# Stacked projections, a reordered GCN product, 12 squares kept by a later stage and wider last norms in a fused four-layer graph network

### Which function is being tuned?

```python
def hops(x):                       # L0, tanh hops, W[k] is 128 x 64
    for k in range(2):
        x = tanh(concatenate([adj @ x, x], axis=1) @ W[k])
    return x
def gcn(x):                        # L1
    deg = adj.sum(axis=0) + 1.0
    dinv = rsqrt(deg)
    z = dinv[:, None] * (x @ Wg)
    return relu(dinv[:, None] * (adj.T @ z + z) + b)
def cheb(x):                       # L2
    t = [x, adj @ x]
    t += [2.0 * (adj @ t[-1]) - t[-2]]
    t += [2.0 * (adj @ t[-1]) - t[-2]]
    return sum(t[k] @ weight[k] for k in range(4))
def gat(x): ...                    # L3, attention over the edges of adj, relu
x = layernorm(x + hops(x)); x = layernorm(x + gcn(x))
x = layernorm(x + cheb(x)); x = layernorm(x + gat(x))
```

### What does the change do?

Four parts change together. (1) In the two hop stages, ACT copies the two 64-partition halves of the sum bank apart, DVE adds them and the far part, the transposed own rows go to the other 64 partitions of the same tile, and one product with a 128 x 64 stack of both weights replaces two or three products per block; the first Chebyshev term's own projection (`filter0`) is folded into the stacked product in the same way, and the transpose and the projection of y3 take two blocks at once. (2) The GCN product is formed as ((adj + I).T @ (dinv * y1)) @ Wg: DVE adds the identity to the diagonal blocks in SBUF, and the transposes of y1 and the projections to z fall away. (3) For 12 squares above the diagonal in rows 0 to 3 the first stage stores nothing; the second stage loads them from `adj`, transposes them and stores them, and the transposed product reads the same loaded square instead of loading it again. (4) The last norms take groups of 8, 8, 8, 4, 2 and 2 blocks instead of eight of 4.

```diff
-WIDE = 4
+WIDE = 8
+LAST_NORMS = [range(0, 8), range(8, 16), range(16, 24), range(24, 28), range(28, 30), range(30, 32)]
...
 def is_early(i, k):
-    return True
+    return i > 3 or (k - i) % 2 == 0
...
-ROWS_AFTER, Z_AFTER, PULL_AFTER = 1, 1, 2
-FLIP_AFTER = {7: 4, 6: 4, 5: 4, 4: 4, 3: 4, 2: 6, 1: 7}
+ROWS_AFTER = 2
+PULL_AFTER = {6: 7, 7: 6, 5: 6, 4: 5, 3: 6, 2: 6, 1: 7}
...
-SUMMED_NO = {key: n for n, key in enumerate(s for s in SUMS if s[0] in (CHEB1, CHEB2) or s[0] == CHEB3 and s[1])}
+SUMMED_NO = {key: n for n, key in enumerate(s for s in SUMS if s[0] != CHEB3 or s[1])}
...
-        x0 = y1 = y2 = y3 = vectors[:, :, 0, :]
+        x0 = y1 = y2 = vectors[:, :, 0, :]
...
+        def y3_of(blocks):
+            pairs = vectors[:, blocks, :, :].rearrange("p (c h) s f -> p c h s f", h=2)
+            return pairs[:, :, 0, 0:2, :]
...
-            for i in range(PANELS):
-                sp.wait_ge(out_ready, i + 1)
-                sp.dma_start(rows_of(out_rows, i), rows_of(normed_out, i)).then_inc(out_stored, 16)
-            sp.wait_ge(out_stored, 16 * PANELS)
+            for n, blocks in enumerate(LAST_NORMS):
+                rows = slice(blocks[0], blocks[-1] + 1)
+                sp.wait_ge(out_ready, n + 1)
+                sp.dma_start(out_rows[:, rows, :], normed_out[:, rows, :]).then_inc(out_stored, 16)
+            sp.wait_ge(out_stored, 16 * len(LAST_NORMS))
...
-            for b in range(BLOCKS):
-                pool.indirect_dma_start(attended[:, b, :], None, feats_dram[:, :],
-                                        bass.IndirectOffsetOnAxis(neighbour_u[:, b:b + 1], 0))\
-                    .then_inc(gathered[b // PB], 16)
+            for n, blocks in enumerate(LAST_NORMS):
+                for b in blocks:
+                    pool.indirect_dma_start(attended[:, b, :], None, feats_dram[:, :],
+                                            bass.IndirectOffsetOnAxis(neighbour_u[:, b:b + 1], 0))\
+                        .then_inc(gathered[n], 16)
...
-                pe.wait_ge(rows_taken, ROWS_NO["z", i] + 1)
+                pe.wait_ge(z_ready, ROW_ORDER[HOP2].index(i) + 1)
+                pe.wait_ge(diagonal_raised, ROW_ORDER[HOP2].index(i) + 1)
...
-                pe.wait_ge(near_taken, NEAR_NO[HOP1, i] + 1)
-                terms = [(flip_x_of(("x0", i)), upper(W_H1X)), (sums_of(HOP1, i), stack[:, S_H1A, :])]
-                if i:
-                    pe.wait_ge(far_taken, FAR_NO[HOP1, i] + 1)
-                    terms.append((low[:, i, :], upper(W_H1A)))
-                project(F, terms)
+                pe.wait_ge(summed, SUMMED_NO[HOP1, i] + 1)
+                project(F, [(sums_of(HOP1, i), stack[:, S_H1, :])])
...
-                        if i:
-                            hop1_rows(i - 1)
+                    if at == 1 and i:
+                        hop1_rows(i - 1)
...
-                pe.wait_ge(near_taken, NEAR_NO[HOP2, i] + 1)
-                terms = [(flip_x_of(("x1", i)), upper(W_H2X)), (sums_of(HOP2, i), stack[:, S_H2A, :])]
-                if i:
-                    terms.append((low[:, i, :], lower(W_H2A)))
-                project(F, terms)
-            def flip_y1(i):
-                pe.wait_ge(y1_ready, ROW_ORDER[HOP2].index(i) + 1)
-                flip(("y1", i), y1, i)
-            def z_rows(i):
-                next_rows(("z", i))
-                pe.wait_ge(flip_taken, FLIP_NO["y1", i] + 1)
-                project(F, [(flip_y_of(("y1", i)), upper(W_GCN))])
+                pe.wait_ge(summed, SUMMED_NO[HOP2, i] + 1)
+                project(F, [(sums_of(HOP2, i), stack[:, S_H2, :])])
...
-                    project(F, [(pulled_acc[:, k // 2, :], ident[:, F * (k % 2):F * (k % 2) + F])])
+                    project(F, [(pulled_acc[:, k // 2, :], wb[:, W_GCN, F * (k % 2):F * (k % 2) + F])])
                 else:
                     pe.wait_ge(pull_joined, PANELS - 1 - k)
-                    project(F, [(pulled_sums[:, k % CUTS, :], stack[:, S_ONE, :])])
+                    project(F, [(pulled_sums[:, k % CUTS, :], stack[:, S_GCN, :])])
...
-            def filter0(i):
-                next_rows(("f0", i))
-                pe.wait_ge(flip_taken, FLIP_NO["y2", i] + 1)
-                project(F, [(flip_x_of(("y2", i)), upper(W_C0))])
...
-                project(P, [(sums_of(CHEB1, i), stack_wide[:, 0, :])])
+                project(P, [(sums_of(CHEB1, i), stack_wide[:, S_ODD if i % 2 else S_EVEN, :])])
...
-                flip(("y3", i), y3, i)
+                next_flip(("y3", i))
+                for c in range(PB // 2):
+                    two = vectors[:, i * PB + 2 * c, 0:2, :].rearrange("p h f -> p (h f)")
+                    ins = pe.transpose(pe_flip[:, c * P:(c + 1) * P], two, ident[:, :])
+                ins.then_inc(flip_filled, 1)
...
-                project(F + 2 * H, [(flip_y_of(("y3", i)), gat_w[:, :])])
+                for b in range(PB):
+                    c = b // 2
+                    ins = pe.matmul(pe_rows[:, b, 0:F + 2 * H], flip_y_of(("y3", i))[:, c * P:(c + 1) * P],
+                                    gat_w[:, b % 2, :], start=True, stop=True)
+                ins.then_inc(rows_filled, 1)
...
+            def take_halves(stage, i):
+                half = sum_side(stage, i)
+                act.wait_ge(multiplied, LAST_OF[stage, i, False] + 1)
+                await_sums(act, stage, i)
+                act.activation(half_of(stage, i)[half, :], pe_near[F:P, :], ACT.Copy).then_inc(halved, 1)
+                act.activation(sums_of(stage, i)[half, :], pe_near[0:F, :], ACT.Copy).then_inc(near_taken, 1)
...
+            def take_flip(name, i):
+                stage = FLIP_STAGE[name]
+                half = flip_side(stage, i)
+                act.wait_ge(flip_filled, FLIP_NO[name, i] + 1)
+                await_sums(act, stage, i)
+                act.activation(sums_of(stage, i)[half, :], pe_flip[0:F, :], ACT.Copy).then_inc(flip_taken, 1)
...
-                for s, w in ((S_H1A, W_H1A), (S_H2A, W_H2A), (S_C3, W_C3)):
-                    mark(dve.tensor_tensor(stack[:, s, :], wb[:, w, 0:F], wb[:, w, F:2 * F], ALU.add))
+                for s, up, down in ((S_H1, W_H1A, W_H1X), (S_H2, W_H2X, W_H2A), (S_GCN, W_GCN, W_GCN), (S_C3, W_C3, W_C3)):
...
+            def add_halves(stage, i):
+                half = sum_side(stage, i)
+                to = sums_of(stage, i)[half, :]
+                dve.wait_ge(halved, SUM_NO[stage, i] + 1)
+                dve.wait_ge(near_taken, NEAR_NO[stage, i] + 1)
+                ins = dve.tensor_tensor(to, to, half_of(stage, i)[half, :], ALU.add)
+                if i:
+                    link(ins)
+                    dve.wait_ge(far_taken, FAR_NO[HOP1, i] + 1)
+                    ins = dve.tensor_tensor(to, to, low[half, i, :], ALU.add)
+                ins.then_inc(summed, 1)
...
+                dve.wait_ge(y1_ready, n + 1)
+                dve.tensor_tensor(rows_of(z, i), rows_of(y1, i), wide(dinv[:, of_panel(i)], PB), ALU.mult)\
+                    .then_inc(z_ready, 1)
...
+            def raise_diagonal(i):
+                square = (PULL if is_early(i, i) else HOP2, i, i)
+                dve.wait_ge(loaded[SLOT[square]], 16 * LOADS[square])
+                if square in TURN_NO:
+                    dve.wait_ge(turned, PB * TURN_NO[square] + PB)
+                start = SLOT[square] * TILE
+                own = arena[:, start:start + PB * (PANEL + P)].rearrange("p (m n) -> p m n", m=PB)[:, :, 0:P]
+                dve.tensor_tensor(own, own, ident[:, :].unsqueeze(1).to_broadcast([P, PB, P]), ALU.add)\
+                    .then_inc(diagonal_raised, 1)
...
-                dve.tensor_tensor(work, pe_rows[:, :, 0:F], rows_of(z, k), ALU.add).then_inc(rows_taken, 1)
+                dve.tensor_tensor(work, pe_rows[:, :, 0:F], wide(dinv[:, of_panel(k)], PB), ALU.mult).then_inc(rows_taken, 1)
                 dve.wait_ge(rows_taken, ROWS_NO["pulled", k] + 1)
-                link(dve.tensor_tensor(work, work, wide(dinv[:, of_panel(k)], PB), ALU.mult))
...
-            def take_f0(i):
-                dve.wait_ge(rows_filled, ROWS_NO["f0", i] + 1)
-                dve.tensor_copy(rows_of(filtered, i), pe_rows[:, :, 0:F]).then_inc(rows_taken, 1)
...
+                dve.tensor_tensor(rows_of(filtered, i), pe_rows[:, :, F:2 * F], rows_of(y2, i), ALU.add)\
...
+            def add_side(i):
+                half, other = sum_side(CHEB1, i), flip_side(CHEB1, i)
+                to = sums_of(CHEB1, i)[half, :]
+                dve.wait_ge(halved, SUM_NO[CHEB1, i] + 1)
+                dve.tensor_tensor(to, pe_near[other, :], to, ALU.add).then_inc(near_taken, 1)
+                dve.wait_ge(near_taken, NEAR_NO[CHEB1, i] + 1)
+                if i:
+                    ins = dve.tensor_tensor(to, to, below[half, i // 2, :], ALU.add)
+                    if i == PANELS - 1:
+                        ins.then_inc(summed, 1)
+                    else:
+                        link(ins)
...
```

(134 more changed lines are left out.)

111 lines of the change are left out of this document (43 added, 68 removed).

### Where does the old version spend its time?

One profiled execution on the slowest core, in us unless ns is written; L12 is line 12 of the kernel. 1 busy time (PEld: TensorE's weight loads), 2 busy tenths in 40 slices (PEclk: granted clock), 3 DMA queues, 4 the chain that ended last, 5 costly groups with the idle time before them and its releaser, 6 DMA issues.

```text
span 1107.4 us, 12117 instructions
## 1 busy us (share of the span) xinstructions
PE 960.7 (87%) x4400; PEld 470.6 (42%) x4400; DVE 466.1 (42%) x1337; ACT 215.8 (19%) x623; POOL 68.3 (6%) x82
## 2 busy tenths in 40 slices
PE   4888899999999899998788888999999999989600
PEld 3445556566565534443233222454444444434300
DVE  5545556556652522223176331232114311354467
ACT  3555555555443100000000000100000000011100
POOL 2000000000000000000000010021112200000073
PEclk9999999999999999999999999999999999999755
DMA  9999999999999979999999999999988998995011
GB/s 284 416 410 410 413 412 405 414 413 410 413 415 424 341 290 386 411 407 387 387 390 401 397 418 421 420 418 418 393 313 332 368 366 315 360 422 194 15 42 37
DMA packets 119872, 395.58 MB, mean 357 GB/s; under 512 B 21504, under 2 KB 21504, under 8 KB 89600
## 3 DMA queue, kind: packets, MB, share of 16 engines
q1 hardware_dynamic: 105024, 317.74, 74.2%
q10 hardware_dynamic: 11200, 67.57, 14.7%
q0 software_dynamic: 3584, 9.44, 2.6%
HBM read 325.52 MB, written 69.21 MB: 356 GB/s over the span
## 4 chain that ended last, share of the span: by engine, by line
PE 60%; DMA 28%; DVE 6%; SPq 4%; issue 1%; ACT 1%; POOL 0%; DVEq 0%; ACTq 0%
PE pe_far L683 26%; DMA arena<-in_adj_dram 21%; PE pe_near L686 12%; PE pe_rows L750 7%; DMA arena<-turned_scratch 6%; PE pe_turn L656 6%; SPq L562 3%; PE pe_far L717 2%; PE pe_far L686 2%; PE pe_more L717 2%; PE pe_flip L743 1%; PE pe_turn L729 1%; SPq L567 1%; DVE root_t L1146 1%; DVE root_t L1145 1%
## 5 line engine op out<-in xcount | busy, mean ns | idle before, releaser
L683 PE MATMUL pe_far<-arena,vectors 128*128 128x512 f32 x672 | 296.7, 593 | 0.6 <-DVE vectors L1392 0.5
L686 PE MATMUL pe_near<-arena,vectors 128*64 128x512 f32 x880 | 214.2, 605 | 4.4 <-ACT sums L1014 2.6
L1179 DVE MAX8 top<-arena 128x8 f32<-128x512 f32 x256 | 158.3, 681 | 134.7 <-DMA arena<-in_adj_dram 134.5
L683 PEld LDWEIGHTS pe_far<-arena,vectors 128*128 128x128 f32 x672 | 124.0, 190 | 139.3 <-issue 131.8
L1006 ACT ACTIVATE arena<-pe_turn 128x512 f32<-128x512 f32 x256 | 149.2, 597 | 119.2 <-PE pe_turn L656 118.2
L656 PE MATMUL pe_turn<-ident,arena 128*128 128x128 f32 x1024 | 140.1, 282 | 32.2 <-DMA arena<-in_adj_dram 15.9
L656 PEld LDWEIGHTS pe_turn<-ident,arena 128*128 128x128 f32 x1024 | 115.2, 144 | 84.0 <-DMA arena<-in_adj_dram 33.2
L686 PEld LDWEIGHTS pe_near<-arena,vectors 128*64 128x64 f32 x880 | 57.6, 137 | 108.8 <-issue 93.0
L1014 ACT ACTIVATE sums<-pe_near 128x512 f32<-128x512 f32 x36 | 21.5, 596 | 413.0 <-PE pe_near L686 413.0
L620 POOL DMA_INDIRECT pulled_sums<-in_adj_dram,cut_no_u x32 | 30.6, 956 | 856.9 <-DVE vectors L1172 626.5
L1375 DVE TENSOR_TENSOR sums<-sums,pe_far 64x512 f32<-64x512 f32 x14 | 9.5, 679 | 135.5 <-PE pe_far L683 135.5
(11 more groups left out here) (124 smaller groups left out, 628.1 us busy)
## 6 DMA issues: line engine op xcount, KB each, us to landing
arena<-turned_scratch SPq DMA_DIRECT2D x172, 1024.0 KB, 12.5
arena<-in_adj_dram SPq DMA_DIRECT2D x128, 1024.0 KB, 19.8
turned_scratch<-arena ACTq DMA_DIRECT2D x64, 1024.0 KB, 7.8
vectors<-in_x_dram SPq DMA_DIRECT2D x8, 128.0 KB, 6.5
feats_scratch<-below SPq DMA_DIRECT2D x8, 128.0 KB, 2.5
out_dram<-shared SPq DMA_DIRECT2D x8, 128.0 KB, 2.0
pulled_sums<-in_adj_dram,cut_no_u POOLq DMA_INDIRECT x32, 7.2
vectors<-feats_scratch,neighbour_u POOLq DMA_INDIRECT x32, 2.4
```

Source lines behind the costliest of these rows:

```text
L683: ins = pe.matmul(bank[:, :], vectors[:, k * PB + b, slot:slot + 2, :].rearrange("p a f -> p (a f)"), tile, start=(first and b == 0), stop ...
L686: ins = pe.matmul(bank[side(b), :], vectors[:, k * PB + b, slot, :], tile, start=(first and b < 2), stop=(last and b >= 2))
L1179: ins = dve.max(top8[:, m, :], slot_of(SLOT[square])[:, m, :])
```

### What were the times without the change?

| | us |
|---|---|
| median of 3 runs | 1113.61 (1112.06 to 1117.3) |
| profiled execution, its own time | 1109.17 |
| its span | 1107.4 |
| PE busy | 960.7 (87%) |
| DVE busy | 466.1 (42%) |
| ACT busy | 215.8 (19%) |
| chain that ended last | PE 60%, DMA 28%, DVE 6%, SP queue 4% |
| DMA traffic | 395.58 MB, mean 357 GB/s |

### What did the forecast say?

Bounds change by stage: DMA full with PE partly idle, or both full. First stage 25 us, Chebyshev 8 and y3 steps 2 sum to 35 us saved, second stage and tail nothing: 1079 us, 1062 to 1100 with 8 chances in 10.

### Did it help?

Faster: a run takes 3.3% less time than it did.

The changed kernel took 1077.87 us (median of 4 runs, 1075.19 to 1081.02) beside 1114.45 us before (1112.06 to 1117.3): a ratio of 0.9674 with a 95% interval of 0.9651 to 0.9697. The profiled execution took 1077.4 us, its span 1075.4 us.

The account below looks back on a forecast made before the run.

Parts of the forecast that it names:

- The first stage ends some 25 us earlier: First stage: 12 of 64 stores go, PE is 14 us shorter and early DMA waits vanish, so it ends 25 us earlier.
- The 14 us of PE: First stage: shorter projections save 28 us of PE over all panels, half of it in this stage.
- The stages behind it keep their length: Second stage: 14 + 17 us saved on PE cancel 26 us added; 12 stores replace 12 loads, so length stays.
- the 12 transposes moved there: Second stage: 12 transposed squares at 2.2 us each add 26 us of PE.
- the transposes of y1 were put at 8.7 us: The y1 transposes fall away, claimed about as long as the z projections' 8.7 us.
- The Chebyshev stages lose 8 us: Chebyshev stages: the first Chebyshev projections, 8 at 1.1 us, fall away, saving about 8 us.
- the halved steps of y3: Chebyshev stages: halving the y3 steps saves 2 us.
- The end stays within 2 us of before: Tail: regrouped norms give nothing; the first group waits for four gathers more, and the sum ends within 2 us.
- The durations of the norms: Tail: a norm of 8 blocks was estimated at 7.6 us, one of 2 blocks at 4.8.
- The rival, 1120 us: Second stage: shared squares hold up to seven of ten ring slots, 26 us become waits, 1120 us; slower overall 0.04.

Follow-up runs that it names:

- kept squares alone: The kernel before with only part 3 added: 12 squares above the diagonal not stored by the first stage but loaded, transposed and stored by the second; 1104.07 us, ratio 0.9917.

### Why was the prediction right, and which of its terms were not?

**The main cause.** The kernel streams 1 MB squares of `adj` through SBUF in a first stage (the first hop), a second (the second hop, the GCN product and part of the first Chebyshev product) and three Chebyshev stages. The gain comes mostly from the first stage, which ends at 326.3 us in place of 351.4: 25.1 of the 32.0 us by which the two profiled executions differ (the medians differ by 36.6). It takes two things at once: 12 of its 64 stores of 1 MB are gone, and PE has 13 us less to do. With the 12 stores put back, the shorter products gained only 2.9 us there (348.5 us), and PE's waits for loads of `adj` rose to 20.8 us, from 15.9 before the change. With the stores taken out alone, those waits fell to nothing and the stage ended at 334.9 us, with PE busy 224.7 of its last 224.9 us. Once DMA no longer held it, PE's work counted in full: forming each product of the changed kernel three times over, so that each panel has 24 instructions again in place of 8, cost 13.4 us there, 7 panels at the 1.9 us that a projection of 24 instructions takes longer than one of 8.

The forecast was 1079 us, and 1077.87 was measured. That the two lie 1.1 us apart is in part luck: the forecast gain was 35 us, and the profiles show 32.0, since the end cost 3.1 us that the forecast did not have; the medians show 36.6. Step by step:

1. *The first stage ends some 25 us earlier, because PE has 14 us less and its early waits for DMA go.* It came out as 25.1 us: PE was busy 13.0 us less (319.2 to 306.2 us) and idle 12.1 us less. What the sum did not say is that the parts aren't independent. The 14 us of PE, read as a gain of its own, is worth 2.9 us while the stores stay.

2. *The stages behind it keep their length, because the removed projections and transposes cancel the 12 transposes moved there, 26 us, and DMA has as many transfers as before.* The length held (350.3 and 349.8 us), but the prices of its two sides were too high. One size was wrong already in PE's own time: the transposes of y1 were put at 8.7 us, but 64 fewer small transposes took 10.3 us less in all, and those of y1 are half of them, so 5 us. With the 12 squares stored by the first stage again, the stretch was 8 us shorter, not 26 (the transposes themselves are 24.2 us of PE, by 164.3 less 140.1 us); with the 12 squares moved and no projection removed, it was 11 us longer, not 26; and 15 us of PE work added there cost 8.7. So PE's work comes through at a third to three fifths in this stretch. By what PE was busy there it is about half: 304.9 us in the changed kernel, 286.8 with the 12 squares stored by the first stage again, 18 us for a difference of 8. The stretch carries 128 transfers of 1 MB in every version, and at 410 GB/s they alone are 327 us; in its part from 500 to 676 us the changed kernel moves 405 GB/s with DMA full, as this row of the busy times shows:

```profile
500.00:676.10 176.10, 151.35 (x658) 54.83 (x655) 71.30 (x214) 7.52 (x14) 3.19 (x3) 0.99 1.03 405
```

   The two mis-sized sides cancelled, so the sum was not harmed, but that is luck and not a sound price. The Trainium skill, "DMA: Bandwidth & Descriptors", section "Where 436 GB/s comes from", gives 435 GB/s as the ceiling of the ports between DMA and SBUF; the full stretches here, at 405 to 416 GB/s, lie a little under it. The same section says that for transfers between HBM and SBUF the limit of HBM per core, about 358 GB/s, binds; loads and stores together went above that here, so the measured figures decide.

3. *The Chebyshev stages lose 8 us, and the halved steps of y3 another 2.* The first Chebyshev stage lost 6.2 us, the second nothing, and the third, up to the first gather, 3.3. So 9.5 for a forecast of 10.

4. *The end stays within 2 us of before.* This term failed. Between the two profiles the wide norms cost 3.1 us, and with groups of four put back in the changed kernel the stretch from the first gather to the end fell by 4.3 us (59.3 to 55.0) and the median by 4.0 us, to 1073.83. The profile of before hid 1.2 us of this: its fourth gather landed after 3.75 us, where 2.47 and 2.51 us were measured in the two other profiles with groups of four, both with an end of 55.0 us. The durations of the norms were right (7.5 to 7.8 us for eight blocks where 7.6 was estimated, 4.7 for two where 4.8 was). But the step's own numbers do not give nothing: with a gather every 1.25 us the 24th starts 29.0 us after the first, and with 3.8 us to the norm and 22.9 us of norms behind it the last norm ends at 55.7 us, against 7.8 + 8 x 5.73 = 53.6 us before, 2.1 us later. Missing from it altogether is that wide DVE operations slow the gathers beside them, by 1.8 us up to the 24th. In the changed kernel the last wide norm starts 33.7 us after the first gather, and 22.7 us of norms follow from there, one behind the other.

5. *The rival, 1120 us: shared squares hold slots until loads can't run ahead, and the second stage gives all back.* It did not come about with the whole change. A smaller cost is there: in the first part of the second stage DMA moved 361 GB/s in the changed kernel, 370 in the kernel before (351 to 500 us), and 397 with the 12 squares stored by the first stage. The two rows that are furthest apart, the changed kernel first (PE, weight loads, DVE, ACT and POOL busy, granted clock, DMA share, GB/s):

```profile
326.30:500.00 173.70, 153.58 (x763) 67.93 (x764) 63.14 (x200) 41.29 (x79) 0.00 (x0) 0.96 0.94 361
348.00:500.00 152.00, 131.20 (x572) 47.88 (x570) 63.85 (x201) 16.67 (x31) 0.00 (x0) 0.97 1.02 397
```

   The queue of the loads waited there for slots that PE's products had still to free, 158 of 174 us in the changed kernel and 94 of 152 us with the squares stored by the first stage. Whether it is the slots that the shared squares hold, or PE's 12 squares of transposes holding back the products, no run told apart.

**The parts by their worth.** By medians, all but the kept squares is worth 24.3 us (1114.67 to 1090.38); its profile shows 2.9 us in the first stage, 8.5 in the second, 6.2 in the first Chebyshev stage and 4.1 in the third, less 3.0 at the end. How this divides between the stacked products and the reordered GCN product was not tried. The kept squares alone are worth 10.6 us (1114.67 to 1104.07); the profile shows 16.5 us in the first stage, 10.9 given back in the second, and 1.2 at the end, where nothing was changed. On top of the others they are worth 12.5 us (1090.38 to 1077.87).

### What carries over to other kernels?

Where PE and DMA are both near full, a saving on one of them is no term to add up by itself: work out the stage's end for each limit, and take the later. Here the first stage ended at 348.5 us with all stores and the short products, at 334.9 with fewer stores and the long ones, and at 351.4 with both the stores and the long products, 2.9 us behind the later of the two. Taking a store out of a stage that DMA holds can pay even if transposes move to a later one, but price the receiving stage by what it has to spare. Before joining small steps behind a stream of gathers, write down when the last group can start and what is still behind it. Here the norms took 8.0 us less in all, and the end still came 4.3 us later.

### What did the runs show of the hardware?

**When a two-input DVE operation holds back a gather.** GpSimd issues each gather of 128 rows as an indirect DMA, whose issue takes 0.94 or 0.95 us when nothing slows it. The very first takes 1.19 us in every profile, with no such operation beside it. In the changed kernel eight others took longer, 1.09 to 1.45 us. Each of these started inside a DVE operation of 128x512 that reads two inputs in SBUF (0.69 us long), and each ended 0.81 or 0.82 us after that operation did. One of them (start, duration, engine):

```profile
1038.44 0.69 DVE L1504 TENSOR_TENSOR half_sums<-vectors,per_row 128x512 f32<-128x512 f32 x1 [3.56 <-DMA vectors<-feats_scratch,neighbour_u]
1038.49 1.45 POOL L646 DMA_INDIRECT vectors<-feats_scratch,neighbour_u  x1 [0.30 <-issue]
```

With groups of four the operations are 128x256 and 0.42 us long. A gather that starts inside one ends by the same 0.81 to 0.83 us behind it, so it is held back to 1.07 us at most. The gathers of the changed kernel that started inside a reduction with one input of 128x512 (at 1029.20 and 1040.25 us, for example) took 0.94 us. The order of the two starts counts: a gather that started 0.01 us after a two-input operation of 128x256 took 0.94 us, and that operation took 0.47 us in place of 0.42.

The Trainium skill, "SBUF — State Buffer", section "Who interferes with whom", says that VectorE with two inputs in SBUF contends with reads of GpSimd. The traces agree with it; that it is the read of the indices that waits was not tried.
